# Attention and mixture of experts on one core: row maxima handed over in quarters, with a lead that grows from seven to twelve units

## The chip, the core and the metric

One core of a Trainium2 chip runs the whole kernel. The metric is the device time of one execution in microseconds (us), lower is better. Times inside an execution are counted from the first instruction.

## What is computed

The input x is 16 batches of 512 rows of 128 numbers. Per batch:

```python
x = x + attention(layernorm(x))        # 16 heads of 8, softmax over 512 keys, scale 1/sqrt(128)
x = x + experts(layernorm(x))          # 8 experts, the best 2 weighted, silu(gate) * up, down
```

The change touches the attention alone. Its softmax is `exp(scale * (q.k - max))`, where the maximum is that of a query's 512 scores.

## The kernel before

A batch has 16 heads, 8 pairs of heads, and 4 tiles of 128 rows. Its attention is done in 16 units (`UNITS`); a unit is four heads and one tile of keys, so units 0 to 3 do the first four heads, units 4 to 7 the next four, and so on. Units are counted through the program: unit 16 is the first of batch 1.

Every score is computed twice. First a *maximum*: `score_for_max` (L1096) puts the scores of a pair of heads for 128 queries into one of two buffers of `pair_ps` (TensorE, two matmuls), and VectorE takes the row maxima (`take_max`, L723, reduce at L730). A batch has 32 of these (`OPS`). Later `score` (L1112) computes the scores transposed, with two more rows in the operands: these rows hold the negative maxima, so that the shift is part of the product. ScalarE takes the exponential out of a ring of three PSUM slots (`ring_ps`, L1044), and `weigh` (L1123) multiplies with v. The probabilities of unit u are weighed in unit u+1.

Between the two stands the *handover* of the maxima, here for half a batch, 16 maxima, at a time:

- GpSimd splits them into two bfloat16 parts (L659, L662; `max_split`),
- TensorE transposes these (L1084), in a slot of the ring, and ScalarE copies the result out (L970; `maxT`),
- SyncE writes them to a scratch in device memory (L474), waits for it, and reads them back into the two extra rows of the query operand (`load_shift`, L471 to L480), in two transfers (L479).

The first score of unit 0 or 8 of a batch waits for the rows of its half (L1117).

The order on each engine is written out by hand: `ORDER` (L51 to L68) has one line per unit of a period of 16, and `jobs()` (L86) walks it for all batches. `s0` to `s3` are the scores of a unit, `m0` and `m1` two maxima, `w` weighs the unit before, `maxT0` and `maxT1` are the transposes of the halves, `x`, `q`, `k`, `v` normalise and project a later batch, `take` and `turn` bring out the result of four heads. Maxima run `LEAD` = 12 units ahead of the exponentials: there are two in each unit from unit -12 on, 24 before the first score, and none in the last 12 units.

SyncE issues nearly all transfers, in the order of its own loop over units g (L520 to L555): in one g the x of a later batch (`load_x`), then `load_shift`, then `put` (q or k parts of the next batch to device memory, six transfers), then `load_rows` (those of the next batch from device memory into the row buffers, four per half, `T_ROWS`), then x again for the residual (`x_all`), then expert weights. For batch 1, the parts of k are put at g = -2, its rows are loaded at g = -2 and 0, `x_all` at g = 1 and the `xin` of batch 3 at g = 3. For batch 2 each is 16 later. The rows wait for the k parts, which come from TensorE's k product (L1072, in line 12 of `ORDER`) over ScalarE (L958) and GpSimd (L569 to L579). SyncE stays in a wait until it is met, and everything behind it stays with it.

## Time and profile before

| | us |
|---|---|
| median of 3 runs | 1064.8 (1058.9 to 1064.91) |
| the profiled execution | 1063.82 |
| its span, first to last instruction | 1062.0 |
| first maximum on VectorE | 24.75 |
| first score | 52.81 |
| one batch in the middle | 42.96 |

The attention runs from the first score to about 750 us, the rest is experts. In the middle of the attention all batches take the same time to 0.05 us. TensorE has two clock levels, 1.2 and 2.4 GHz; the profile gives the granted clock as a share of the higher one (0.50 or 1.00, and between them where a window holds both). The profiled execution took 1.0 us less than the median, and its time stands 1.8 us above its span.

### The profile page before, as it was taken

The numbers are of one execution on the slowest core, as the hardware profiler recorded it, in microseconds if no ns is written. First come the engines' busy times: TensorE is split into PE (matmuls) and PEld (weight loads), VectorE is DVE, ScalarE is ACT, GpSimd is POOL, SyncE is SP. The second block draws the span as 40 slices with busy tenths as digits, with TensorE's granted clock in tenths as the row PEclk, the third lists the DMA queues.
The fourth block names the chain that finished last, engine by engine and source line by source line (L and its number), as shares of the span: only waits on it lengthen the run. The fifth ranks groups of instructions, "written<-read, shape, count | busy, mean of one in ns | idle before, by whom it ended". The sixth has DMA issues, their size and how long they took to land.

```text
span 1062.0 us, 18732 instructions
## 1 busy us (share of the span) xinstructions
PE 1012.0 (95%) x6056; PEld 446.0 (42%) x6056; DVE 919.9 (87%) x1436; ACT 804.1 (76%) x1553; POOL 414.6 (39%) x511
## 2 busy tenths in 40 slices
PE   3699999999999999999999999989899999999998
PEld 1123222222222222223222222223487788788786
DVE  3989999999999999999999998995588889877875
ACT  2078888888888888888888888777567766766654
POOL 5232232653223323323233331002266656655564
PEclk8589999999999999999999999999799999999999
DMA  5353562542534516335255252300431441343250
GB/s 134 79 100 78 126 127 62 108 86 62 111 81 92 111 40 129 84 65 113 61 111 93 51 106 74 55 13 2 160 137 45 179 170 45 146 170 115 77 179 20
DMA packets 72337, 100.84 MB, mean 95 GB/s; under 512 B 9712, under 2 KB 61680, under 8 KB 70192
## 3 DMA queue, kind: packets, MB, share of 16 engines
q1 hardware_dynamic: 71536, 98.93, 37.0%
q8 instruction: 48, 0.79, 0.3%
q10 hardware_dynamic: 704, 0.72, 0.2%
q14 instruction: 49, 0.40, 0.1%
HBM read 69.47 MB, written 30.15 MB: 94 GB/s over the span
## 4 chain that ended last, share of the span: by engine, by line
PE 77%; DVE 17%; issue 3%; ACT 1%; DMA 1%; SPq 0%; POOL 0%; ACTq 0%; DVEq 0%; POOLq 0%
PE pv_ps L1132 20%; PE ring_ps L1120 14%; DVE neg_max L730 13%; PE pair_ps L1107 9%; PE ring_ps L1139 4%; PE ring_ps L1141 4%; PE ring_ps L1140 4%; PE pair_ps L1092 3%; PE pv_ps L1212 3%; PE pv_ps L1214 3%; PE pv_ps L1213 3%; PE ring_ps L1069 2%; PE ring_ps L1072 2%; PE ring_ps L1076 2%; PE pair_ps L1139 1%
## 5 line engine op out<-in xcount | busy, mean ns | idle before, releaser
L730 DVE TENSOR_REDUCE neg_max<-pair_ps 128x2 f32<-128x1024 f32 x512 | 598.9, 1220 | 35.4 <-PE pair_ps L1107 32.7
L1044 ACT ACTIVATE probs<-ring_ps 128x512 f32<-128x512 f32 x1024 | 538.1, 603 | 92.5 <-PE ring_ps L1120 80.0
L1120 PE MATMUL ring_ps<-rows_all 50*128 50x512 bf16 x1024 | 281.0, 387 | 3.7 <-ACT probs L1044 1.5
L1132 PE MATMUL pv_ps<-probs,v_all 128*32 128x512 f32 x2048 | 277.4, 614 | 0.8 <-ACT ctxT L920 0.2
L1107 PE MATMUL pair_ps<-rows_all 48*128 48x512 bf16 x1024 | 231.2, 394 | 26.6 <-DVE neg_max L730 14.6
L1120 PEld LDWEIGHTS ring_ps<-rows_all 50*128 50x128 bf16 x1024 | 72.5, 94 | 271.1 <-ACT probs L1044 206.9
L601 POOL TENSOR_TENSOR gate_wgt<-gate_act,rows_all 128x512 f32<-128x512 f32 x88 | 113.5, 1292 | 107.0 <-ACT gate_act L999 106.9
L1107 PEld LDWEIGHTS pair_ps<-rows_all 48*128 48x128 bf16 x1024 | 52.2, 94 | 130.7 <-DVE neg_max L730 70.2
L659 POOL CAST max_split<-neg_max 128x32 bf16<-128x32 f32 x32 | 6.7, 209 | 254.5 <-DVE neg_max L730 254.5
L999 ACT ACTIVATE gate_act<-ring_ps 128x512 f32<-128x512 f32 x128 | 77.2, 603 | 12.4 <-PE ring_ps L1141 12.1
L1139 PE MATMUL ring_ps<-xnT_hi,w_gu_hi 128*128 128x512 f32 x192 | 80.7, 420 | 0.6 <-DVE hidden_lo L876 0.6
L1141 PE MATMUL ring_ps<-xnT_hi,w_gu_lo 128*128 128x512 f32 x192 | 75.9, 395 | 0.0
L1140 PE MATMUL ring_ps<-xnT_lo,w_gu_hi 128*128 128x512 f32 x192 | 75.8, 395 | 0.0
L1132 PEld LDWEIGHTS pv_ps<-probs,v_all 128*32 128x32 f32 x2048 | 40.9, 108 | 76.8 <-issue 70.4
L993 ACT CAST hidden_hi<-ring_ps 128x512 fp32r<-128x512 f32 x64 | 37.6, 588 | 46.7 <-DVE ring_ps L881 46.7
L993 ACT CAST hidden_hi<-pair_ps 128x512 fp32r<-128x512 f32 x64 | 37.7, 588 | 40.0 <-DVE pair_ps L881 40.0
L601 POOL TENSOR_TENSOR gate_wgt<-gate_act,v_all 128x512 f32<-128x512 f32 x40 | 51.6, 1292 | 35.5 <-ACT gate_act L999 35.5
L876 DVE TENSOR_TENSOR hidden_lo<-pair_ps,hidden_hi 128x512 fp32r<-128x512 f32 x64 | 44.1, 689 | 17.5 <-ACT hidden_hi L993 15.6
L876 DVE TENSOR_TENSOR hidden_lo<-ring_ps,hidden_hi 128x512 fp32r<-128x512 f32 x64 | 44.1, 689 | 13.5 <-ACT hidden_hi L993 11.9
L632 POOL TENSOR_SCALAR ln_var<-ln_mv 128x4 f32<-128x4 f32 x16 | 3.7, 233 | 123.6 <-DVE ln_mv L705 123.6
L1212 PE MATMUL pv_ps<-hidden_hi,w_down_hi 128*128 128x512 f32 x128 | 50.8, 397 | 1.1 <-DVE hidden_lo L876 1.0
L881 DVE TENSOR_TENSOR pair_ps<-pair_ps,gate_wgt 128x512 f32<-128x512 f32 x64 | 44.4, 694 | 7.4 <-PE pair_ps L1141 7.0
(125 smaller groups left out, 1281.6 us busy)
## 6 DMA issues: line engine op xcount, KB each, us to landing
rows_all<-route_scratch SPq DMA_DIRECT2D x11, 1536.0 KB, 10.9
q_scratch<-q_split SPq DMA_DIRECT2D x96, 128.0 KB, 2.4
rows_all<-q_scratch SPq DMA_DIRECT2D x62, 192.0 KB, 5.4
rows_all<-k_scratch SPq DMA_DIRECT2D x62, 192.0 KB, 6.0
k_scratch<-k_split SPq DMA_DIRECT2D x92, 128.0 KB, 2.4
v_all<-route_scratch SPq DMA_DIRECT2D x5, 1536.0 KB, 8.6
rows_all<-route_scratch SPq DMA_DIRECT2D x11, 512.0 KB, 7.5
xin<-n_L_attn_embeddings_dram SPq DMA_DIRECT2D x16, 256.0 KB, 8.0
```

The source lines that it names most:

```text
L601: nc.gpsimd.tensor_tensor(gate_wgt[:, m % 2], gate_act[:, m % 2], route_all[b % RRING][:, e], ALU.mult).then_inc(gate_wgt_done, 1)
L730: nc.vector.reduce_max(neg_max[:, half, :, pair, t], pair_of(("max", b, n)), AX.X, negate=True).then_inc(pair_taken, 1)
L876: nc.vector.tensor_tensor(hidden_lo[:, m % HRING], up_ps[m % 2], hidden_hi[:, m % HRING].bitcast(FP32), ALU.subtract).then_inc(hidden_lo_d ...
L999: nc.scalar.activation(gate_act[:, m % 2], gate_ps[m % 2], ACT.Silu).then_inc(gate_act_done, 1)
L1044: nc.scalar.activation(probs[:, g % 2, k % GH], slot(("score", b, k)), ACT.Exp, scale=SCALE).then_inc(probs_done, 1)
L1107: last = nc.tensor.matmul(pair_of(("max", b, n))[:, r], q_rows[b % 2][rows, half * HALF + pair, t * 128:(t + 1) * 128], k_rows[b % 2][rows ...
L1120: nc.tensor.matmul(slot(("score", b, GH * u + j)), k_rows[b % 2][rows, pair, t * 128:(t + 1) * 128], q_rows[b % 2][rows, pair, :], start=T ...
L1132: last = nc.tensor.matmul(pv_ps[32 * j:32 * j + 32, :], v_ext[b % 2][:, t, GH * grp + j], probs[:, u % 2, j], start=t == 0, stop=t == NT - 1)
L1139: nc.tensor.matmul(where, w_gu_hi[:, e, columns], x_hi, start=True, stop=False)
L1140: nc.tensor.matmul(where, w_gu_hi[:, e, columns], x_lo, start=False, stop=False)
L1141: return nc.tensor.matmul(where, w_gu_lo[:, e, columns], x_hi, start=False, stop=True)
L1212: nc.tensor.matmul(y_ps, w_down_hi[:, e], hidden_hi[:, m % HRING], start=e == 0, stop=False)
```

## The change

- Before the first score there are 14 maxima in place of 24: two in each of units -12 to -6, none in -5 to -1, two in each unit from 0 on. Ten units (6, 10, 14, 22, 26, 30, 38, 42, 46, 54) take a third one, right behind their second, so the lead is 12 units again from unit 54 on.
- The first three batches are handed over in quarters, 8 maxima each. The transpose of a quarter stands behind `s1` of the unit two after the one with its last maximum, its split is at that unit and its `load_shift` three units after it. The first score of units 0, 4, 8 and 12 of these batches waits for its quarter. Each transpose and each copy is of 32 rows in place of 64, a written quarter is 8 KB in place of 16.
- Later batches are handed over in halves as before.

By the numbers in the code, a quarter (batch, k) is transposed in unit T and needed in unit N: (0,0) -7 and 0; (0,1) 2 and 4; (0,2) 6 and 8; (0,3) 10 and 12; (1,0) 13 and 16; (1,1) 17 and 20; (1,2) 21 and 24; (1,3) 24 and 28; (2,0) 28 and 32; (2,1) 32 and 36; (2,2) 35 and 40; (2,3) 39 and 44.

```diff
-    LEAD = 12
+    LEAD, AHEAD = 12, 7
+    QUARTERED = 3
+    MORE_AT = (6, 10, 14, 22, 26, 30, 38, 42, 46, 54)
...
+    for g in range(-LEAD, UNITS * B):
+        for i in range(2):
+            count = (1 if g < AHEAD - LEAD or g >= 0 else 0) + (1 if i == 1 and g in MORE_AT else 0)
+            ops_at[g, i] = range(n, min(n + count, OPS * B))
...
+    turn_unit = {(b, k): unit_of_op[OPS * b + OPS // 4 * (k + 1) - 1] + 2 for b in range(QUARTERED) for k in range(4)}
...
+                if name == "s1":
+                    for (b, k), when in turn_unit.items():
+                        if when == g:
+                            yield "outmaxT", b, k
+                            yield "maxT", b, k
...
+    split_unit = {(b, k): turn_unit[b, k] - 2 if b < QUARTERED else UNITS * b + unit_of(f"maxT{k}") - 1 for b, k in piece_at}
+    shift_unit = {(b, k): turn_unit[b, k] + 1 if b < QUARTERED else UNITS * b + unit_of(f"maxT{k}") + 1 for b, k in piece_at}
...
+                    sp.wait_ge(maxT_done, n + 1)
+                    sp.dma_start(max_scratch[b % 2, half, quarters].rearrange("h j r (x c) -> (h j r x) c", c=128),
+                                 maxT[32 * quarters.start:32 * quarters.stop, half]).then_inc(max_written, 16)
+                    sp.wait_ge(max_written, 16 * (n + 1))
+                    sp.wait_ge(max_rows_in, 32 * n)
...
-                    if u % (UNITS // 2) == 0 and j == 0:
-                        pe.wait_ge(max_rows_in, 32 * (2 * b + u // (UNITS // 2) + 1))
+                    span = UNITS // pieces(b)
+                    if u % span == 0 and j == 0:
+                        pe.wait_ge(max_rows_in, 32 * (piece_at[b, u // span] + 1))
```

TensorE ahead of the first score, before the change. `pair_ps<-rows_all` is a maximum (two matmuls each), `max_split` the transpose of the handover, `w_qk` with `xnT` first the q and then the k product of batch 1, `ring_ps<-rows_all` scores:

```order
L1107 MATMUL pair_ps<-rows_all 128x512 x2
L1064 MATMUL ring_ps<-ident,xn 128x128 x4
L1107 MATMUL pair_ps<-rows_all 128x512 x10
L1069 MATMUL ring_ps<-xnT,w_qk 128x512
L1107 MATMUL pair_ps<-rows_all 128x512 x20
L1072 MATMUL ring_ps<-xnT,w_qk 128x512
L1107 MATMUL pair_ps<-rows_all 128x512 x4
L1084 MATMUL ring_ps<-ident_bf,max_split 64x128
L1107 MATMUL pair_ps<-rows_all 128x512 x12
L1120 MATMUL ring_ps<-rows_all 128x512 x3
```

The same place of the changed kernel:

```order
L1152 MATMUL pair_ps<-rows_all 128x512 x2
L1106 MATMUL ring_ps<-ident,xn 128x128 x4
L1152 MATMUL pair_ps<-rows_all 128x512 x10
L1111 MATMUL ring_ps<-xnT,w_qk 128x512
L1152 MATMUL pair_ps<-rows_all 128x512 x8
L1128 MATMUL ring_ps<-ident_bf,max_split 32x128
L1152 MATMUL pair_ps<-rows_all 128x512 x8
L1114 MATMUL ring_ps<-xnT,w_qk 128x512
L1166 MATMUL ring_ps<-rows_all 128x512 x3
```

The transpose stands behind 10 maxima and not 18, the k product behind 14 and not 16, the first score behind 14 and not 24.

SyncE at the turn from batch 0 to batch 1, before the change, from the last two of the eight row loads of batch 2. `max_scratch<-maxT` and `rows_all<-max_scratch` are the write and the two reads of a handover, here for the second half of batch 1 (needed in unit 24):

```order
L469 DMA rows_all<-q_scratch 48x2048
L469 DMA rows_all<-k_scratch 48x2048
L546 DMA x_all<-in_L_attn_embeddings_dram 128x4x128
L550 DMA w_raw<-in_L_ffn_gate_up_proj_dram 128x256
L551 DMA w_raw<-in_L_ffn_down_proj_dram 128x128
L439 DMA xin<-in_L_attn_embeddings_dram 128x4x128
L550 DMA w_raw<-in_L_ffn_gate_up_proj_dram 128x256
L551 DMA w_raw<-in_L_ffn_down_proj_dram 128x128
L474 DMA max_scratch<-maxT 64x128
L479 DMA rows_all<-max_scratch 2x2048 x2
```

The same place of the changed kernel, where the handover is quarter (1,1), needed in unit 20:

```order
L505 DMA rows_all<-q_scratch 48x2048
L505 DMA rows_all<-k_scratch 48x2048
L585 DMA x_all<-in_L_attn_embeddings_dram 128x4x128
L513 DMA max_scratch<-maxT 32x128
L518 DMA rows_all<-max_scratch 2x1024 x2
L589 DMA w_raw<-in_L_ffn_gate_up_proj_dram 128x256
L590 DMA w_raw<-in_L_ffn_down_proj_dram 128x128
L475 DMA xin<-in_L_attn_embeddings_dram 128x4x128
```

The handover now stands directly behind the row loads and `x_all`, ahead of the expert weights and of `xin`. At the same place one batch earlier the sequence is the same before and after the change: eight row loads of batch 1, `x_all`, `xin`, then a handover; before it is the second half of batch 0, needed in unit 8, after it is quarter (0,1), needed in unit 4.

## Rows read from the trace of the kernel before

**Rows 1.** Windows, one batch: length, busy (count) of PE, PEld, DVE, ACT, POOL; clock, DMA.

```profile
272.57:315.53 42.96, 42.65 (x291) 12.32 (x291) 40.49 (x49) 37.71 (x75) 13.56 (x19) 1.00 0.41 88
```

**Rows 2.** Lines of the same batch: busy us, mean ns, idle before and its releaser.

```profile
L730 DVE TENSOR_REDUCE neg_max<-pair_ps 128x2 f32<-128x1024 f32 x33 | 38.7, 1220 | 1.5 <-PE pair_ps L1107 1.3
...
L1107 PE MATMUL pair_ps<-rows_all 48*128 48x512 bf16 x64 | 14.2, 382 | 0.1
...
L1084 PE MATMUL ring_ps<-ident_bf,max_split 128*64 128x128 bf16 x2 | 0.5, 243 | 0.0
```

**Rows 3.** Timeline, 33 to 55 us: start, length, what, idle before it.

```profile
33.08 11.41 DVE L730 TENSOR_REDUCE neg_max<-pair_ps 128x2 f32<-128x1024 f32 x10 [0.99 <-PE pair_ps L1107]
33.18 0.61 POOL L573 CAST q_split<-qk_full 128x512 bf16<-128x512 f32 x1 [10.78 <-ACT qk_full L939]
33.82 3.77 SPq L450 DMA_DIRECT2D q_scratch<-q_split  x6
...
42.81 2.07 PE L1072 MATMUL ring_ps<-xnT,w_qk 128*128 128x512 f32 x2
...
46.13 0.26 ACT L970 COPY maxT<-ring_ps 64x128 bf16<-64x128 bf16 x1 [0.63 <-PE ring_ps L1084]
...
46.42 0.48 SPq L474 DMA_DIRECT2D max_scratch<-maxT  x1
...
48.15 0.56 SPq L479 DMA_DIRECT2D rows_all<-max_scratch  x2
48.16 1.15 POOL L579 TENSOR_TENSOR k_split<-qk_rest,k_split 128x512 bf16<-128x512 f32 x1
48.76 3.75 SPq L450 DMA_DIRECT2D k_scratch<-k_split  x6
```

**Rows 4.** Timeline of SyncE's queue: loads of batch 1 into the row buffers.

```profile
54.36 0.32 SPq L469 DMA_DIRECT2D rows_all<-q_scratch  x1
...
59.69 0.51 SPq L439 DMA_DIRECT2D xin<-n_L_attn_embeddings_dram  x1
```

**Rows 5.** Windows: end of those loads, clock, then a short idle of PE.

```profile
61.00:62.00 1.00, 0.83 (x6) 0.09 (x1) 0.42 (x1) 0.94 (x2) 1.00 (x2) 0.96 1.07 156
66.00:67.00 1.00, 0.96 (x10) 0.24 (x12) 0.82 (x1) 1.00 (x3) 0.00 (x0) 1.00 0.78 215
67.00:68.00 1.00, 1.00 (x11) 0.16 (x11) 1.00 (x2) 1.00 (x3) 0.00 (x0) 1.00 0.02 7
676.00:678.00 2.00, 0.61 (x4) 0.12 (x4) 2.00 (x7) 1.43 (x4) 0.00 (x0) 1.00 0.00 0
678.00:680.00 2.00, 1.89 (x12) 0.36 (x12) 2.00 (x3) 0.44 (x1) 0.00 (x0) 0.72 0.00 0
680.00:682.00 2.00, 2.00 (x10) 0.97 (x9) 1.86 (x11) 1.08 (x2) 0.31 (x2) 0.50 0.00 0
```

**Rows 6.** Transfers by line, page: KB each, median us to landing.

```profile
rows_all<-q_scratch SPq DMA_DIRECT2D x62, 192.0 KB, 5.4
...
xin<-n_L_attn_embeddings_dram SPq DMA_DIRECT2D x16, 256.0 KB, 8.0
```

**Rows 7.** Line L439, loads of x: us from issue to landing.

```profile
DMA to landing us min/median/max: 3.0/8.0/10.7
```

**Rows 8.** Tile max_scratch, handover of the maxima: us from issue to landing.

```profile
DMA to landing us min/median/max: 1.7/1.7/3.6
```

**Rows 9.** Timeline of TensorE: first score, unit 4 of batches 0 and 1.

```profile
52.81 1.05 PE L1120 MATMUL ring_ps<-rows_all 50*128 50x512 bf16 x3
...
65.77 0.38 PE L1120 MATMUL ring_ps<-rows_all 50*128 50x512 bf16 x1
...
108.74 0.38 PE L1120 MATMUL ring_ps<-rows_all 50*128 50x512 bf16 x1
```

**Rows 10.** Timeline of SyncE's queue: loads of batch 2 into the row buffers.

```profile
101.60 0.32 SPq L469 DMA_DIRECT2D rows_all<-q_scratch  x1
...
105.22 0.43 SPq L546 DMA_DIRECT2D x_all<-n_L_attn_embeddings_dram  x1
```

More of the change, by code:

```diff
@@ L77, in attention_moe_kernel, with pieces, half_and_quarters, earlier_piece @@
             JOBS.append((None, u + word.count("+") - word.count("-"), name))
+    ops_at, n = {}, 0
+    for g in range(-LEAD, UNITS * B):
+        for i in range(2):
+            count = (1 if g < AHEAD - LEAD or g >= 0 else 0) + (1 if i == 1 and g in MORE_AT else 0)
+            ops_at[g, i] = range(n, min(n + count, OPS * B))
+            n = ops_at[g, i].stop
+    unit_of_op = {n: g for (g, i), ns in ops_at.items() for n in ns}
+    def pieces(b):
+        return 4 if b < QUARTERED else 2
+    piece_at = {piece: n for n, piece in enumerate((b, k) for b in range(B) for k in range(pieces(b)))}
+    turn_unit = {(b, k): unit_of_op[OPS * b + OPS // 4 * (k + 1) - 1] + 2 for b in range(QUARTERED) for k in range(4)}
+    def half_and_quarters(b, k):
+        if pieces(b) == 2:
+            return k, slice(0, 2)
+        return k // 2, slice(k % 2, k % 2 + 1)
+    def earlier_piece(b, k):
+        half = half_and_quarters(b, k)[0]
+        return piece_at[b - 1, pieces(b - 1) // 2 * (half + 1) - 1]
     SLOTS, FIRST, LATE, EARLY = E * B, -56, 0, 2
@@ L96, in jobs @@
                     yield "score", g // UNITS, GH * (g % UNITS) + int(name[1:])
-                elif name[0] == "m" and name[1:].isdigit() and 0 <= g + LEAD < UNITS * B:
-                    yield "max", (g + LEAD) // UNITS, 2 * ((g + LEAD) % UNITS) + int(name[1:])
+                if name == "s1":
[3 more added lines that the diff above has]
+                            yield "maxT", b, k
+                if name[0] == "m" and name[1:].isdigit():
+                    for n in ops_at.get((g, int(name[1:])), ()):
+                        yield "max", n // OPS, n % OPS
                 elif name == "w" and 0 <= g - 1 < UNITS * B:
@@ L105, in jobs @@
                         yield name[:4], b, grp
+                elif "maxT" in name and period + BATCH_OF[name[-5:]] < QUARTERED:
+                    continue
                 elif name in BATCH_OF or name[:3] == "out":
@@ L117, in attention_moe_kernel @@
     T_STATS, T_Q, T_K = unit_of("stats"), unit_of("q"), unit_of("k")
-    T_SPLIT = tuple(unit_of(f"maxT{half}") - 1 for half in range(2))
+    split_unit = {(b, k): turn_unit[b, k] - 2 if b < QUARTERED else UNITS * b + unit_of(f"maxT{k}") - 1 for b, k in piece_at}
+    shift_unit = {(b, k): turn_unit[b, k] + 1 if b < QUARTERED else UNITS * b + unit_of(f"maxT{k}") + 1 for b, k in piece_at}
     T_LOAD_X = T_STATS - 13
@@ L121, in attention_moe_kernel @@
     T_ROWS = (T_PUT_K, -UNITS)
-    T_SHIFT = tuple(unit_of(f"maxT{half}") + 1 for half in range(2))
     T_LOAD_X1, T_X1 = 1, UNITS + 4
@@ L221, in attention_moe_kernel @@
             neg_max = sb("neg_max", [128, 2, 2, HALF, NT], FP32, one)
-            max_split = sb("max_split", [128, 2, SHIFTS, 2 * HALF * NT], BF16, one)
+            max_split = sb("max_split", [128, 2, 2, SHIFTS, HALF * NT], BF16, one)
             maxT = sb("maxT", [SHIFTS * 2 * HALF * NT, 2, 128], BF16, one)
@@ L523, in _ @@
                         load_x(b)
-                    for half in range(2):
-                        b = batch_at(g, T_SHIFT[half])
-                        if b is not None:
-                            load_shift(b, half)
+                    for b, k in piece_at:
+                        if shift_unit[b, k] == g:
+                            load_shift(b, k)
                     b = batch_at(g, T_PUT_Q)
@@ L966, in take_side @@
                     if kind == "maxT":
-                        act.wait_ge(maxT_ready, 2 * b + k + 1)
+                        half, quarters = half_and_quarters(b, k)
+                        rows = slice(32 * quarters.start, 32 * quarters.stop)
+                        act.wait_ge(maxT_ready, piece_at[b, k] + 1)
                         if b > 0:
-                            act.wait_ge(max_written, 16 * (2 * b + k - 1))
-                        nc.scalar.copy(maxT[:, k], where[0:64, 0:64].bitcast(BF16)).then_inc(maxT_done, 1)
+                            act.wait_ge(max_written, 16 * (earlier_piece(b, k) + 1))
+                        nc.scalar.copy(maxT[rows, half], where[rows, 0:64].bitcast(BF16)).then_inc(maxT_done, 1)
                 act.wait_ge(weights_in, 32)
@@ L1079, in fill_side @@
                     if kind == "maxT":
-                        pe.wait_ge(max_split_done, 2 * b + k + 1)
+                        half, quarters = half_and_quarters(b, k)
+                        rows = slice(32 * quarters.start, 32 * quarters.stop)
+                        pe.wait_ge(max_split_done, piece_at[b, k] + 1)
                         if b == 0:
@@ L1083, in fill_side @@
                         wait_slot(pe, (kind, b, k))
-                        nc.tensor.transpose(where[0:64, 0:64].bitcast(BF16), max_split[:, k].rearrange("q j n -> q (j n)"),
+                        nc.tensor.transpose(where[rows, 0:64].bitcast(BF16),
+                                            max_split[:, half, quarters].rearrange("q h j n -> q (h j n)"),
                                             ident_bf[:]).then_inc(maxT_ready, 1)
```

42 lines of the change are left out of this document (21 added, 21 removed).

## The prediction

> **What bounds the kernel now.** Read the windows by batch first. In a batch from the middle TensorE is busy for 42.65 of 42.96 us, VectorE for 40.49, ScalarE for 37.71 [rows 1]. So TensorE is the bound of the attention with VectorE close behind, and of the reduces, 1.17 us each (38.7 / 33), only 1.5 us are lost to waiting [rows 2]. What the change can win lies elsewhere: in the timeline of the first 53 us, where TensorE does maxima only and VectorE sets the pace with 11.41 / 10 = 1.14 us each [rows 3], until the first score at 52.81 [rows 9]. Read then SyncE's queue and the DMA windows at the turn of the first batches [rows 4, 5, 10]: each time 2 MB of rows and x keep the transfer engines full for over ten us. Whoever issues behind them waits.
>
> **The change, part by part.**
>
> *First score (A).* The six maxima ahead of the q product are untouched; the seventh starts at 33.08 [rows 3]. The eighth ends at 33.08 + 2 x 1.14 = 35.4. GpSimd now splits the maxima first: of the 1.6 us from the last reduce of the half (33.08 + 11.41 = 44.5) to ScalarE's copy at 46.13 [rows 3], which hold splits, transpose and waiting, I give the splits a third, 0.5. So the q split, at 33.18 before, starts at 35.9, 2.7 later. TensorE transposes behind the tenth maximum and ScalarE has copied by 36.8. But SyncE has the q parts in front: their issue ended at 33.82 + 3.77 = 37.6 and now ends at 40.3. Then write and reads as in the half: 46.42 to 48.15 for the write [rows 3], a transfer of 1.7 us for the reads [rows 8], 3.7 in all with issue. First score at about 44.1 in place of 52.81: -8.7. The k product is not in its way: behind 14 maxima it starts at 42.81 - 2 x 1.14 = 40.5 and takes 2.1.
>
> *Unit 4 (B).* Before, its first score came at 65.77 [rows 9], 13.0 us behind the first one, the larger part at half clock (full clock in the window from 61 on [rows 5]). Now TensorE gets there at 44.1 + 13.0 = 57.1 and must wait for quarter (0,1). SyncE issues this quarter behind the eight row loads of batch 1, `x_all` and `xin`. Those start when the k parts are written. Before: k product 42.81, last k part done 48.16 + 1.15 = 49.31 (6.5 later), put ended 48.76 + 3.75 = 52.51, rows from 54.36 (1.85 later), issue over at 60.20, transfer engines empty at 66.8 (share 0.78 in the window from 66, 0.02 in the next), 12.4 behind the first row load [rows 3 to 5]. Now: 40.5, 47.0, 47.6 (one issue of 0.6 behind the last part), rows from 49.5, issue over at 55.3, engines empty at 49.5 + 12.4 = 61.9. Does the quarter's write wait for that? A load of x takes 3.0 us from issue to landing at best, and 8.0 in the median, where it stands behind rows [rows 7]; a handover takes 1.7 mostly and 3.6 at worst [rows 8]. So I let the write stand in line. Behind the drained queue the write needs another 0.9 and the reads 1.7: rows at 64.5. Unit 4 then starts at 64.5 against 65.77 before, with 7.4 us of waiting: A + B = -8.7 + 7.4 = -1.3. An error in A cancels here, since the loads and not TensorE set unit 4. Bounds -4 (x loads not in front) and +2.
>
> *Clock.* After a stretch in which PE was busy for 0.61 of 2.00 us, the granted clock fell to 0.72 and 0.50 in the next two windows of 2 us: (0.28 + 0.50) x 2 = 1.6 us of full-speed work lost [rows 5]. Two long idle stretches (this and the next) cost 2 x 1.6 = 3.2; bounds 0 and 6.
>
> *Quarters (0,2), (0,3) (C).* They have two units, less the half unit that `s1` and the transpose take: some 1.7 x 42.96 / 16 = 4.6 us. The handover needs 0.25 on TensorE, 0.26 on ScalarE behind an allowance of 0.6 for the exponentials queued there, 1.7 for the write, 0.55 to issue the reads and 1.7 for their landing: 5.1 [rows 2, 3, 8]. 0.5 each: +1.0; bounds 0 and 3. Here the size of the write does not help: the Trainium skill, in "DMA: Bandwidth & Descriptors", section "Anatomy of one DMA", gives a transfer about 2.0 us whatever its size, plus its bytes. With 2.0 in place of 1.7 for both transfers C would be +2.2, an estimate from that page; the measured 1.7 is nearer to this kernel's queue, and I keep it.
>
> *Quarter (1,1) (D).* It is transposed in unit 17 and needed in unit 20, whose first score came at 108.74 [rows 9]. The row loads of batch 2 start at 101.60, and `x_all` is issued by 105.65 [rows 10]; the write now stands right behind it. Rows and `x_all` are 8 x 192 + 256 = 1792 of the 2048 KB that took 12.4 us [rows 4 to 6]: 12.4 x 1792 / 2048 = 10.9, so drained at 112.5, rows of the quarter at 115.1 with the same 2.6. Before, the half needed in unit 24 had ample time. +6.3, all on TensorE, which has nothing else in its queue; bounds 2 and 8.
>
> *Quarter (2,1) (E).* Same place, one batch later, but `load_shift` is at g = 33, ahead of `x_all` (-1.6), and the put of k no longer waits behind a handover (46.42 to 48.71 in the half, -2.3 [rows 3]). 6.3 - 3.9 = 2.4: +2.4; bounds 0 and 6.3. The other quarters have their handover clear of the loads, or four and more units.
>
> *Ten maxima inside the attention (F).* Before they cost VectorE's pace in A. Now they cost TensorE 14.2 / 64 = 0.22 each if the two matmuls run side by side, 0.44 if not [rows 2]; three in a batch also fill VectorE: 40.49 + 3 x 1.17 = 44.0 against 42.96 [rows 1], but in batches 0 and 1 the waits of B and D give VectorE time to spare. I take 0.33: +3.3. Bounds 2.2 and, at VectorE's full price, 11.7.
>
> *Six more transposes (G).* 0.25 each on TensorE [rows 2]: +1.5; their copies (0.26 [rows 3]) go beside TensorE, since ScalarE has 5 us free per batch, and so do the splits on GpSimd. Bounds 0 and 3.
>
> Sum: -1.3 + 3.2 + 1.0 + 6.3 + 2.4 + 3.3 + 1.5 = +16.4, and 1063.8 + 16.4 = 1080.2. The lead is 12 again at unit 54 and the end is unchanged. The profiled execution is 1.0 below the median of the runs, which is within their scatter; I keep 1080.
>
> **Rivals.**
>
> *The small write passes the loads (ends not slower).* If the write and the reads of a quarter land within their usual 1.7 us whatever is queued ahead, nothing stalls at units 4 and 20 beyond C. For it: the transfer is 8 KB, and the typical landing is 1.7 [rows 8]. Against it: the x loads' 8.0 for 3.0 [rows 7]. The time: A -8.7, three short waits as in C +1.5, F with VectorE as the limit in two batches +4, G +1.5: -1.7, 1062.1. It decides wherever the write lands less than 5 us behind its issue at 55.3. The Trainium skill, in the same page's section "Queues, rings and completion order", has a ground for it: completion isn't first-in first-out for one issuing engine, because a transfer that uses few of the 16 engines can finish ahead of one that uses all. No run here shows it yet for the handover.
>
> *VectorE is the limit after all.* If each of the ten maxima costs its full 1.17 us, F is 11.7 and the sum 16.4 - 3.3 + 11.7 = +24.8: 1088.6. For it: 40.49 of 42.96 busy. Against it: the waits in B and D.
>
> *No wait shows (the gain stays).* The handover is quicker than I think, loads start earlier, C to E vanish: -8.7 + 2.2 = -6.5, 1057.3. Against it the whole queue [rows 4, 10].
>
> That the first score doesn't come earlier at all (handover at 50) would change B's wait but not unit 4's start, so it ends where the forecast does.
>
> **How the numbers follow.** A measurement of this kernel can tell about 1%, 10.6 us, from no change. Forecast 0.62 (1080, own range 1070 to 1090; 0.02 of it under 1%), the passing write 0.20 (1062.1), VectorE 0.10 (1088.6), gain stays 0.08 (1057.3; 0.03 of it better than 1%). Slower by over 1%: 0.60 + 0.10 = 0.70; within: 0.02 + 0.20 + 0.05 = 0.27; faster: 0.03. The range goes from 1061, to take in the passing write, to 1090, for VectorE.
>
> **What would show it.** First score at 43 to 46, and not 53 (A). In the waits, TensorE at its score line released by a transfer, with idle stretches of 5 to 9 us near 57 to 65 and again near 110 (B, D), a clock of 0.50 right behind each, a small one two batches on (E). The write of quarter (0,1) issued near 55 and landing 6 or more us later. Batches from the fourth on at 42.96 us each. I am wrong if unit 4 starts before 62, if that write lands within 3 us, or if the batches with extra maxima, less their waits, take over 45 us.

## The result, and the profile after

The change makes the kernel slower: 1089.54 us (median of 4 runs, 1087.42 to 1097.15) against 1061.93 (4 runs, 1058.9 to 1064.91), ratio 1.0273 [1.0209, 1.0337]. Forecast were 1080 and a range of 1061 to 1090. The profiled execution took 1087.42 us, 23.6 more than that of before, and so did its span (1085.6 for 1062.0).

The trace says where. For each unit I take the start of its first score after the change less that of before. A jump of this difference is time lost (or won) at that unit, and TensorE is so full that little of it is won back before unit 224; a "step" is such a jump.

| unit | 0 | 4 | 8 | 16 | 20 | 32 | 44 | 48 | 64 | 224 | 255 |
|---|---|---|---|---|---|---|---|---|---|---|---|
| after, less before (us) | -8.74 | -0.74 | +4.23 | +6.66 | +11.10 | +14.79 | +18.48 | +21.50 | +23.57 | +23.57 | +23.59 |

The gain is there at unit 0 and gone at unit 4; another 24 us are lost by unit 60, and then nothing more. A batch from the middle takes the same 42.96 us as in [rows 1]:

```profile
509.03:551.99 42.96, 42.65 (x292) 12.32 (x290) 40.50 (x49) 37.72 (x74) 13.54 (x19) 1.00 0.42 82
```

The timeline up to the first score, which answers to [rows 3] and to the first of [rows 9] (start, length, what, idle before it):

```profile
32.95 9.14 DVE L770 TENSOR_REDUCE neg_max<-pair_ps 128x2 f32<-128x1024 f32 x8 [0.99 <-PE pair_ps L1152]
...
36.19 0.26 ACT L1012 COPY maxT<-ring_ps 32x128 bf16<-32x128 bf16 x1 [3.20 <-PE ring_ps L1128]
36.45 3.77 SPq L486 DMA_DIRECT2D q_scratch<-q_split  x6
...
40.26 0.60 SPq L513 DMA_DIRECT2D max_scratch<-maxT  x1
...
42.21 0.55 SPq L518 DMA_DIRECT2D rows_all<-max_scratch  x2
...
44.07 1.03 PE L1166 MATMUL ring_ps<-rows_all 50*128 50x512 bf16 x3 [1.56 <-DMA rows_all<-max_scratch]
```

The quarter's copy is ready at 36.45, but its write is issued at 40.26, behind the six issues of the q parts.

SyncE's queue at the turn to batch 1, answering to [rows 4], and the landing of the handovers, to [rows 8]:

```profile
49.42 0.32 SPq L505 DMA_DIRECT2D rows_all<-q_scratch  x1
...
53.51 0.51 SPq L475 DMA_DIRECT2D xin<-n_L_attn_embeddings_dram  x1
54.06 0.50 SPq L513 DMA_DIRECT2D max_scratch<-maxT  x1
63.34 0.55 SPq L518 DMA_DIRECT2D rows_all<-max_scratch  x2
```

```profile
DMA to landing us min/median/max: 1.3/1.7/9.3
```

The 8 KB write of quarter (0,1), behind 2 MB of rows and x, took 9.3 us to land; SyncE issued the reads then. TensorE's timeline at these two units answers to the other [rows 9]:

```profile
53.23 0.23 PE L1128 MATMUL ring_ps<-ident_bf,max_split 128*32 128x128 bf16 x1 [1.63 <-POOL max_split L703]
...
58.48 0.60 PE L1152 MATMUL pair_ps<-rows_all 48*128 48x512 bf16 x2
65.03 0.60 PE L1166 MATMUL ring_ps<-rows_all 50*128 50x512 bf16 x1 [5.95 <-DMA rows_all<-max_scratch]
...
119.84 0.39 PE L1166 MATMUL ring_ps<-rows_all 50*128 50x512 bf16 x1 [2.39 <-DMA rows_all<-max_scratch]
```

And the windows behind, answering to [rows 5] (columns as in [rows 1]):

```profile
59.00:61.00 2.00, 0.08 (x1) 0.00 (x0) 1.23 (x1) 0.49 (x1) 0.00 (x0) 1.00 1.05 125
61.00:63.00 2.00, 0.00 (x0) 0.00 (x0) 0.00 (x0) 0.00 (x0) 0.00 (x0) 1.00 0.69 178
63.00:65.00 2.00, 0.00 (x0) 0.00 (x0) 0.00 (x0) 0.00 (x0) 0.00 (x0) 0.73 0.01 4
65.00:67.00 2.00, 1.97 (x9) 0.48 (x13) 0.91 (x1) 1.33 (x3) 0.00 (x0) 0.50 0.00 0
...
73.00:75.00 2.00, 2.00 (x15) 0.32 (x7) 0.61 (x2) 0.53 (x2) 0.00 (x0) 0.71 0.00 0
```

TensorE stands still for 6 us, and its granted clock is at half for the first 9 us behind that (0.50 up to 73, 0.71 in the window from there). The waits of TensorE, from 40 to 235 us (total, times, longest):

```profile
PE ring_ps L1166 <- DMA rows_all<-max_scratch: 10.4, 4, 5.9
PE ring_ps L1128 <- POOL max_split L703: 4.4, 3, 1.9
PE pair_ps L1152 <- DVE neg_max L770: 4.1, 8, 0.7
...
PE ring_ps L1166 <- ACT v_all L1004: 1.1, 1, 1.1
```

Besides the transfers, three causes stand here that the sum had priced low or not at all: waits of transposes for their split, of maxima for a pair buffer, of a score for the ring. The experiments take these apart.

### The profile page after: what moved, and what is told of

It reads as the page before. It is cut to its first block, busy times and chain, and to the rows that moved or that the text cites. A ratio compares the mean times of both kernels' runs of the same rounds, so it can differ in the third digit from the quotient of the medians.

```text
span 1085.6 us, 18806 instructions
## 1 busy us (share of the span) xinstructions
PE 1017.4 (94%) x6062; PEld 445.8 (41%) x6062; DVE 920.4 (85%) x1436; ACT 808.0 (74%) x1559; POOL 416.4 (38%) x523
## 4 chain that ended last, share of the span: by engine, by line
PE 76%; DVE 13%; DMA 4%; issue 3%; SPq 2%; ACT 2%; POOL 1%; ACTq 0%; DVEq 0%; POOLq 0%
PE pv_ps L1178 20%; PE ring_ps L1166 14%; PE pair_ps L1152 9%; DVE neg_max L770 9%; PE ring_ps L1185 4%; PE ring_ps L1187 4%; PE ring_ps L1186 4%; PE pv_ps L1258 3%; PE pv_ps L1260 2%; PE pair_ps L1137 2%; PE pv_ps L1259 2%; DMA max_scratch<-maxT 2%; PE ring_ps L1114 2%; PE ring_ps L1111 1%; PE pair_ps L1185 1%
## 5 line engine op out<-in xcount | busy, mean ns | idle before, releaser
L1166 PE MATMUL ring_ps<-rows_all 50*128 50x512 bf16 x1024 | 283.7, 389 | 16.1 <-DMA rows_all<-max_scratch 10.4
L1152 PE MATMUL pair_ps<-rows_all 48*128 48x512 bf16 x1024 | 230.0, 391 | 26.8 <-DVE neg_max L770 13.9
L1166 PEld LDWEIGHTS ring_ps<-rows_all 50*128 50x128 bf16 x1024 | 72.5, 94 | 286.1 <-ACT probs L1086 203.9
L701 POOL CAST max_split<-neg_max 128x32 bf16<-128x32 f32 (+1 forms) x38 | 7.8, 205 | 302.0 <-DVE neg_max L770 302.0
L916 DVE TENSOR_TENSOR hidden_lo<-pair_ps,hidden_hi 128x512 fp32r<-128x512 f32 x64 | 44.1, 689 | 17.5 <-ACT hidden_hi L1035 15.6
L916 DVE TENSOR_TENSOR hidden_lo<-ring_ps,hidden_hi 128x512 fp32r<-128x512 f32 x64 | 44.1, 689 | 13.5 <-ACT hidden_hi L1035 12.0
L1260 PE MATMUL pv_ps<-hidden_hi,w_down_lo 128*128 128x512 f32 x128 | 50.5, 394 | 0.0
```

Of the source, the lines that this page charges most:

```text
L916: nc.vector.tensor_tensor(hidden_lo[:, m % HRING], up_ps[m % 2], hidden_hi[:, m % HRING].bitcast(FP32), ALU.subtract).then_inc(hidden_lo_d ...
L1152: last = nc.tensor.matmul(pair_of(("max", b, n))[:, r], q_rows[b % 2][rows, half * HALF + pair, t * 128:(t + 1) * 128], k_rows[b % 2][rows ...
L1166: nc.tensor.matmul(slot(("score", b, GH * u + j)), k_rows[b % 2][rows, pair, t * 128:(t + 1) * 128], q_rows[b % 2][rows, pair, :], start=T ...
```

## The experiments

The time of one execution scatters by over 1% (before: 1058.31 to 1072.99 us), while the differences of first scores repeat from trace to trace (unit 0 in the kernels that keep order and queue of the start: -8.57 to -9.03). So single runs are read by these differences (L1166 and its likes), and only the two kernels at the end, which came close to before, were timed in several runs. A difference can also hold a stretch at half clock, and these do not all repeat; where one bears on a step, its times are given.

| run | us | first score less before: unit 0 | unit 4 | 20 | 44 | 64 | 224 |
|---|---|---|---|---|---|---|---|
| changed kernel | 1087.42 | -8.74 | -0.74 | +11.10 | +18.48 | +23.57 | +23.57 |
| e1 quarters alone | 1067.45 | -0.08 | +2.90 | +5.27 | +7.97 | +7.97 | +7.96 |
| e8 quarters alone, behind `s3` | 1063.02 | -0.26 | +0.94 | +1.84 | +2.95 | +2.95 | +2.97 |
| e2 rows behind | 1073.71 | -8.80 | -7.07 | -1.65 | +5.71 | +11.86 | +11.85 |
| e11 x behind | 1084.61 | -9.03 | -2.21 | +7.91 | +15.55 | +20.64 | +20.71 |
| e3 other queue | 1094.88 | -10.44 | -2.84 | +10.31 | +26.91 | +33.08 | +33.07 |
| e6 half reduce | 1072.16 | -8.58 | -6.89 | -2.10 | +4.66 | +11.58 | +11.58 |
| e12 half product | 1075.50 | -8.74 | -7.04 | -2.37 | +4.08 | +9.53 | +9.54 |
| e7 third spaced | 1073.61 | -8.57 | -6.89 | -2.51 | +5.49 | +11.76 | +11.77 |
| e5 four in quarters | 1086.42 | -8.58 | +0.04 | +9.39 | +16.89 | +24.49 | +24.53 |
| e4 places | 1114.10 | -8.99 | -7.26 | +0.49 | +6.46 | +10.48 | +49.68 |
| e9 two batches | 1067.46 | -8.83 | -7.78 | -0.80 | +4.73 | +4.74 | +4.76 |
| e10 one batch | 1066.47 | -8.85 | -7.17 | +5.15 | +5.26 | +5.27 | +5.34 |

Before took 1063.14 us beside e1 to e4, 1072.99 beside e5 to e8, a median of 1060.61 (11 runs) beside e9 to e11 and 1064.23 beside e12.

### The quarters alone (e1), and where their transposes stand (e8)

```diff
-    LEAD, AHEAD = 12, 7
+    LEAD, AHEAD = 12, 12
-    MORE_AT = (6, 10, 14, 22, 26, 30, 38, 42, 46, 54)
+    MORE_AT = ()
```

> The three batches in quarters, but with 24 maxima ahead of the first score and none added later, as before the change. It prices six more transposes and smaller handovers alone. Theory (the quarters themselves are cheap, the loss is in the queue and in the added maxima): the first score at 52.8 +- 0.5 as before, no wait of the score line for a transfer over 0.5 us, the attention ends 1 to 4 us later than before. Rival (the quarters cost most of what is left): 8 us or more later.

Without an early start and without third maxima e1 is 7.97 us behind by unit 44, twice the 4 us that I had allowed. Of these, 1.23 us stand at units 4 and 5, where no transpose is near: the granted clock is at half there until 67.4, and was until 61.1 before the change. The window of e1 (columns as in [rows 1]):

```profile
65.00:67.00 2.00, 2.00 (x12) 0.13 (x4) 0.89 (x1) 0.33 (x2) 0.00 (x0) 0.50 0.36 72
```

The other 6.74 us are the quarters. In batch 1 they come in steps of 1.45 behind line 1 of `ORDER`, 0.60 behind line 5, 0.73 behind line 9 and none behind line 13, and in batch 2, which has transposes in lines 1 and 5 alone, in the same 1.45 and 0.60. In line 1 the transpose follows v into the ring of three slots, and the next score waits for ScalarE's copy of v:

```profile
106.19 0.23 PE L1128 MATMUL ring_ps<-ident_bf,max_split 128*32 128x128 bf16 x1
106.35 0.39 PE L1152 MATMUL pair_ps<-rows_all 48*128 48x512 bf16 x2
107.56 0.39 PE L1166 MATMUL ring_ps<-rows_all 50*128 50x512 bf16 x1 [0.82 <-ACT v_all L1004]
```

e8 is e1 with the transposes behind the last score of their unit:

```diff
-                if name == "s1":
+                if name == "s3":
```

> The kernel with quarters alone (24 maxima ahead, no third ones: 1067.45 us, 7.97 us behind at unit 64), with the transposes behind the fourth score of their unit and not behind the second. Theory: a transpose costs what the ring of three slots makes a score wait, and beside v in line 1 two side jobs follow each other in it (steps 1.45 to 1.50); behind the fourth score v has been copied out, so the steps of line 1 fall below 0.8 and the total at unit 64 to 3 to 6 us: 1063 to 1065.5. Rival: each transpose with its copy costs its own time wherever it stands: total stays 7 to 9 at unit 64, time within 1.5 us of 1067.45.

The total at unit 64 falls from 7.97 to 2.95, the step of line 1 from 1.45 to 0.50. Without units 4 and 5 (0.61 us here, at half clock until 64.7) the transposes cost 2.34 us in place of 6.74. TensorE's waits of e1 from 54 to 235 us are 3.7 us, all for ScalarE: 2.2 for the copy of v, 0.8 for exponentials, 0.7 for the copy of the normalised x; those of e8 name nothing.

So a transpose costs little by its own 0.25 us and much by the slot of the ring that it takes from a score. For line 1 the wait shows this; for lines 5 and 9, where the named waits are 0.2 to 0.4 us each, it is in part argued.

### The loads behind the handovers (e2), and the x alone (e11)

e2 issues the row loads of batches 1 to 3 behind the handovers of quarters 1 and 2 of the batch before, and x and weights later:

```diff
-    T_LOAD_X1, T_X1 = 1, UNITS + 4
-    T_WEIGHTS, T_PARTS = UNITS + 2, 3 * UNITS + 3
...
+    T_LOAD_X1, T_X1 = 4, UNITS + 4
+    T_WEIGHTS, T_PARTS = UNITS + 10, 3 * UNITS + 3
...
-                    for half in range(2):
-                        b = batch_at(g, T_ROWS[half])
-                        if b is not None:
+                    for b, half in rows_unit:
+                        if rows_unit[b, half] == g:
                             load_rows(b, half)
...
```

> The changed kernel, with the row loads of batches 1 to 3 issued behind the handovers of quarters 1 and 2 of the batch before, and the loads of x and of the expert weights moved behind those. Theory (a quarter stands in line behind those loads on SyncE's queue): the write of quarter (0,1) lands within 2 us, units 4, 20 and 36 start without a wait for a transfer, the clock stays at 1.00 from about 53 us on, and the end comes 12 to 16 us earlier than that of the changed kernel: +8 to +12 on the kernel before. Rival (the handover itself is too slow for two units): unit 4 still waits 3 us or more, and less than 6 us are gained.

Unit 4 now starts 7.07 us earlier than before and not 0.74; the long waits for handovers are gone, and with them the half clock behind unit 4:

```profile
65.00:67.00 2.00, 1.93 (x13) 0.37 (x13) 2.00 (x2) 1.80 (x5) 0.00 (x0) 1.00 0.00 0
```

The clock is not at 1.00 from 53 us on, as I had expected: it is at half from 53.4 to 56.8, behind a wait of 1.74 us for a split, and from 186.5 to 190.0. From unit 44 on 11.7 to 12.8 us are saved; the other steps stay, but for those of units 46 and 47 (3.04 us for 1.98), which hold the second of these stretches, and the kernel is still behind before by 11.86 us at unit 64. So the queue and the clock were about half of the 23.6.

e11 moves `x_all` and `xin` alone:

> The changed kernel with the two loads of x (x_all and xin, 256 KB each) issued behind the handover of quarter (0,1), (1,1) and (2,1), and the row loads left in front. Theory: the write stands in line behind the bytes that were issued before it, 12.4 us for 2048 KB, so 512 KB less in front let it land 3.1 us earlier at quarter (0,1): rows at 61.9, unit 4 at 62 and not 65.0, the idle stretch before it 2.5 to 3.5 us and not 5.95; at unit 20 (256 KB less in front) the wait falls from 2.39 to 0.5 to 1.2. Rival: the write waits for something else in the queue (its own issue order or a fixed delay behind any load): unit 4 stays within 1 us of 65.0.

```profile
53.49 0.30 SPq L513 DMA_DIRECT2D max_scratch<-maxT  x1
61.90 0.53 SPq L518 DMA_DIRECT2D rows_all<-max_scratch  x2
```

Half of what I expected: the write landed at 61.90, 1.4 us earlier and not 3.1, and TensorE's wait fell from 5.95 to 4.76. At unit 20 it fell from 2.39 to 1.37, where 0.5 to 1.2 were expected. In both kernels the write of quarter (0,1) landed 0.2 us behind the last load that was issued before it: here the last row load at 61.70, in the changed kernel `xin` at 63.17. So it does stand in line, but I had priced x by its bytes. In the changed kernel the windows of one us show (columns as in [rows 1]) that the last stretch, where x is moved, runs at nearly twice the rate of the rows:

```profile
59.00:60.00 1.00, 0.08 (x1) 0.00 (x0) 0.88 (x1) 0.49 (x1) 0.00 (x0) 1.00 0.85 108
60.00:61.00 1.00, 0.00 (x0) 0.00 (x0) 0.34 (x1) 0.00 (x0) 0.00 (x0) 1.00 1.24 142
61.00:62.00 1.00, 0.00 (x0) 0.00 (x0) 0.00 (x0) 0.00 (x0) 0.00 (x0) 1.00 1.15 293
```

A quarter of the bytes was 1.4 of the 13.9 us from the first row load (49.42) to the reads: bytes alone do not measure the line.

### The handover on ScalarE's queue (e3)

The write of the quarters is issued by ScalarE right behind its copy, and the reads by ScalarE between exponentials:

```diff
-                        if shift_unit[b, k] == g:
+                        if shift_unit[b, k] == g and b >= QUARTERED:
                             load_shift(b, k)
...
+                        if b < QUARTERED:
+                            act.wait_ge(maxT_done, piece_at[b, k] + 1)
+                            nc.scalar.dma_start(max_scratch[...], maxT[rows, half]).then_inc(max_written, 16)
...
```

> The changed kernel, with write and reads of the quarters issued from ScalarE's queue, nothing else moved; the loads of rows and x on SyncE's queue stay where they are. Theory (first in, first out within a queue): the write of quarter (0,1) lands in 1.5 to 4 us in the midst of the row loads, and the wait at unit 4 falls from 6 to under 2 us. Rival (the transfer engines are full, whichever queue asks): the write lands when the loads are through, near 62 us, and the wait stays at 5 us or more.

```profile
52.56 0.31 ACTq L1015 DMA_DIRECT2D max_scratch<-maxT  x1
57.87 0.54 ACTq L1028 DMA_DIRECT2D rows_all<-max_scratch  x2
...
62.93 0.10 PEld L1187 LDWEIGHTS ring_ps<-rows_all 50*128 50x128 bf16 x1 [4.64 <-DMA rows_all<-max_scratch]
```

The write lands 5.3 us behind its issue, not 9.3, but this does not show that a second queue passes the line. It was issued at 52.56, when five of the ten loads were out and not all ten, and it landed between the fourth of them (57.53) and the fifth (58.30). The reads were issued when all ten were out; they took another 5 us and let TensorE go on at 62.93, just behind the landing of the last load (62.85). And ScalarE, which now stands in the waits that SyncE stood in, is late with exponentials (9.5 us in three waits for the write, the longest 6.0). The granted clock also falls to half in three later stretches (108.8 to 119.0, 166.8 to 177.1, 207.8 to 211.2), where that of the changed kernel stays at 1.00. The first score is 1.7 us earlier still, since the q parts are no longer in front of the write (36.48 for 40.26), but the whole is 9.5 us worse than the changed kernel at unit 64. The Trainium skill, "DMA: Bandwidth & Descriptors", section "Issuing engines are not separate DMA queues", says that transfers from all engines run on the same 16 DMA engines and interleave, and that another issuing engine saves only the time of issue. This run agrees with the second part: write and reads stood in line behind the loads that SyncE had issued before them.

### What a third maximum costs (e4, e6, e12, e7)

e4 spreads the ten third maxima over ten batches, one each in lines 6, 8, 9, 10, 12, 14, 1, 3, 5 and 15, with all batches in quarters and rows behind:

```diff
-    QUARTERED = 3
-    MORE_AT = (6, 10, 14, 22, 26, 30, 38, 42, 46, 54)
+    QUARTERED = 16
+    MORE_AT = tuple(UNITS * j + u for j, u in enumerate((6, 8, 9, 10, 12, 14, 1, 3, 5, 15)))
```

> As the run with the row loads behind the handovers, for all batches, with all batches in quarters and the ten added maxima one per batch in the first ten batches, in ten different lines of the period (6, 8, 9, 10, 12, 14, 1, 3, 5, 15). Theory (an added maximum costs where it stands: TensorE is in order and has two buffers, VectorE needs 1.2 us for each): a step of 0.8 to 1.2 us against the kernel before at most of the ten places. Rival (three in a batch overfill VectorE, one does not: 40.5 + 1.2 of 43.0): 0.4 or less at each place. Four transposes per batch to the end, by either: 0.2 to 0.5 us more per batch.

Most of them still cost 0.7 to 1.2 us: 1.03 at unit 8, 1.17 at 25, 1.07 at 96. Where a transpose falls into the same place, the two are not to be told apart. Spread out they are not absorbed. The transposes, which this moves through other lines too, cost most at units 131 and 132, 3.45 and 2.35 us: a wait of 2.86 us for the split, and half clock from 432.1 to 439.0 behind it. And they cost far more than the 0.2 to 0.5 us a batch that I had expected: in batches 11 to 13, which have no third maximum, it is 2.38 us a batch, in the steps of e1 (1.45, 0.60 and 0.73), and at unit 224 e4 is 49.68 us behind.

e6 is e2 with the third maxima reduced over 256 of the 512 keys (the rest of these rows is left out), e12 has their products over the same 256 keys too:

```diff
+                    keys = S // 2 if OPS * b + n in third else S
-                    nc.vector.reduce_max(neg_max[:, half, :, pair, t], pair_of(("max", b, n)), AX.X,
+                    nc.vector.reduce_max(neg_max[:, half, :, pair, t], pair_of(("max", b, n))[:, :, 0:keys], AX.X,
```

> The kernel of the run with row loads behind the handovers (1073.7 us), but each of the ten third maxima is taken by VectorE over the first 256 of the 512 keys alone (this part of the computation is left out; TensorE still writes all scores). Theory: a third maximum costs what VectorE needs for it, since TensorE has two pair buffers and stands behind the reduces: a full reduce is 1.17 us, a half one about 0.6, so the steps of 1.03 to 1.07 (units 8, 16, 24, 32, 40, 48, 56) and 0.74 (12, 28, 44) fall by about 0.55 each, and the time by 4 to 5.5 us, to 1068 to 1070. Rival: TensorE's own work and order set them (two more matmuls of 0.22 to 0.44 and their loads): the steps stay within 0.2 us and the time within 1.5 us of 1073.7.

> As the run with half reduces (1072.2 us), and TensorE's two products for each of the ten third maxima are over the same first 256 of the 512 keys (the other half of these scores is left out). Theory: where the half reduce changed nothing (steps of 0.74 at units 12, 28, 44 and 1.07 at 16 and 32), TensorE's own 0.43 us for the two products is the larger part, one behind the other; halved, these steps fall by 0.2 to 0.25 each, to 0.5 and 0.85, and the steps of 0.50 at units 8, 24 and 56 to 0.3. Rival: they come from what stands around the third maximum in the order (a score or a weighing that is late), not from its work: the steps stay within 0.1 us. The time itself differs by 2 us at most, and by the scatter of single runs it decides nothing.

Neither theory holds everywhere. Half the reduce halves the step where the third maximum stands in line 6 (units 8, 24, 56: 1.03 to 0.50), though not at unit 40 (1.03 to 0.97), and e6 is 1.05 us ahead of e2 at unit 44; it then loses 1.4 more at unit 46, where its clock is at half from 183.6 to 190.4 (e2's from 186.5 to 190.0), so the time says little. In lines 10 and 14 it changes nothing (12: 0.74 and 0.74; 16 and 32: 1.07 and 1.07), nor does half the product (0.76, 1.07, 1.07; it takes 0.1 off at 28, 40 and 44). TensorE's timeline in unit 15 shows why, first e2, then e12:

```profile
91.55 1.01 PE L1153 MATMUL pair_ps<-rows_all 48*128 48x512 bf16 x4
92.39 0.38 PE L1167 MATMUL ring_ps<-rows_all 50*128 50x512 bf16 x2
93.47 0.39 PE L1153 MATMUL pair_ps<-rows_all 48*128 48x512 bf16 x2 [0.69 <-DVE neg_max L771]
```

```profile
90.91 0.90 PE L1156 MATMUL pair_ps<-rows_all 48*128 48x512 bf16 x4
91.64 0.38 PE L1170 MATMUL ring_ps<-rows_all 50*128 50x512 bf16 x2
92.83 0.39 PE L1156 MATMUL pair_ps<-rows_all 48*128 48x512 bf16 x2 [0.80 <-DVE neg_max L773]
```

There are two pair buffers. The third maximum goes into one of them at once, so the next maximum needs the buffer of the one *before* the third, whose full reduce of 1.2 us is still to come. Halving the third frees nothing there: TensorE gains 0.1 and waits 0.1 longer. A third pair buffer, which would test this reading, was not tried.

e7 puts the third maximum behind `s2`, between the first and the second of its unit:

```diff
...
+                if name == "s2":
+                    for n in ops_at.get((g, 2), ()):
+                        yield "max", n // OPS, n % OPS
```

> The kernel of the run with row loads behind the handovers (1073.7 us), with each third maximum not right behind the second of its unit but behind the third score of the unit, between the first maximum and the second. Theory: three reduces in a row overrun two buffers; with other work between them VectorE's spare 2.5 us in a batch can be used, and a step falls from 1.03 to 0.4 to 0.7 us: the time falls by 3 to 6 us, to 1068 to 1071. Rival: in a unit of 2.69 us VectorE has no room for a third reduce of 1.17 us wherever it stands (40.49 of 42.96 us busy): the steps keep their size, time within 1.5 us of 1073.7.

The steps are 0.85 at most places in place of 0.74 to 1.07, and the total is the same (+11.76 for +11.86). The rival stands: in these units there is no room for a third one in either of the two orders.

### The first batch in halves (e5)

```diff
-    QUARTERED = 3
+    QUARTERED = 4
```

> The changed kernel with batch 3 in quarters too, nothing else. In the changed kernel the first scores fall behind those of before by 1.98 us at unit 46 and by 0.96 at unit 53, where batch 3 is the first to be handed over in halves. Theory: these two come from the halves, whose transposes stand in the old lines while the maxima still lag a unit or two; in quarters they go, and two or three quarter transposes of about 1 us each (as in the lines 1, 5 and 9 of the batches before) come in their place: no step above 1.5 us at units 44 to 48, total within 2 us of the changed kernel's (1085.5 to 1089.5). Rival: the third maxima at 42 and 46 make them, whatever the handover is: the steps at 46 and 53 stay, and with the new transposes the time rises by 2 to 4 us.

The steps of the changed kernel at 46 (1.98) and 53 (0.96) go. In their place units 51 and 52 bring 3.16 and 1.25, more than I had expected of any: the quarter's transpose in unit 50 waits 2.85 us for its split, and the clock is at half from 212.7 to 216.1 behind that. So the theory is right on the halves and wrong on the price of what replaces them. The step of 1.98 at unit 46 in the changed kernel is such a wait too, as its timeline at unit 45 shows:

```profile
196.91 0.21 POOL L701 CAST max_split<-neg_max 128x32 bf16<-128x32 f32 x1 [13.98 <-DVE neg_max L770]
...
197.49 0.24 PE L1128 MATMUL ring_ps<-ident_bf,max_split 128*64 128x128 bf16 x1 [1.91 <-POOL max_split L703]
```

The lead is twelve units again only at 54, so the last maxima of batch 3's halves come in units 44 and 52 and not 43 and 51, while the transposes stand in their old lines.

### The trade with all of this mended (e9, e10)

Both have the rows behind, transposes behind `s3`, and a lead that is back at twelve before the first batch in halves needs it:

```diff
-    QUARTERED = 3
-    MORE_AT = (6, 10, 14, 22, 26, 30, 38, 42, 46, 54)
+    QUARTERED = 2
+    MORE_AT = (6, 8, 9, 10, 14, 20, 22, 24, 25, 26)
```

and in e10 `QUARTERED = 1` with the third maxima in units 2 to 11.

> The row loads behind the handovers as before, transposes of the quarters behind the fourth score of their unit, two batches in quarters (0 and 1), and the ten third maxima at units 6, 8, 9, 10, 14, 20, 22, 24, 25, 26, so that the lead is 12 units again when batch 2, the first in halves, has its last maximum before its transpose. Theory: first score 8.7 earlier; ten third maxima of 0.85 to 1.05 give 9.5 back; eight quarter transposes 2.5 to 3; halves of batch 2 nothing, since the step at unit 46 came from a last maximum that was one unit late. So 3 to 4 us behind before at unit 64, no waits for transfers, no step above 1.8: time within 1% of before, 1061 to 1068. Rival: the halves behind a grown lead cost whatever the order (2 to 4 us at units 30 to 37), or third maxima in neighbouring units cost more than alone (1.2 and more each): 1068 to 1075.

> As the run with two batches in quarters, but only batch 0 is, and the ten third maxima stand in the ten units 2 to 11, so that batch 1 goes in halves. Theory: first score 8.7 earlier, four transposes 1.5 to 2, third maxima in neighbouring units cost VectorE's excess over a unit, 3 x 1.17 = 3.5 against 2.69, 0.85 to 1.05 each: 1 to 3 us behind before at unit 32: 1060 to 1066. Rival: the maxima of batch 1 start at unit 6, and its rows, loaded behind the handovers, are not there yet: a wait of 2 to 8 us at TensorE's maxima, 1066 to 1074.

The halves cost nothing any more (+4.73 at unit 32, +4.73 at 44), which bears out the reading of e5's place. In e9 the third maxima and eight transposes give back the whole start and 5 us more. In e10 that reading does not hold: from unit 4 to unit 8 it loses 8.1 us (e9, with fewer third maxima there: 0.9), and its clock is at half from 64.4 to 74.6, where that of e9 stays at 1.00:

```profile
60.00:64.00 4.00, 2.97 (x23) 0.83 (x16) 4.00 (x5) 3.15 (x7) 0.41 (x2) 1.00 1.05 168
68.00:72.00 4.00, 3.52 (x17) 0.47 (x16) 3.21 (x3) 1.68 (x3) 0.00 (x0) 0.50 0.35 89
```

These 10.2 us at half clock are 5.1 us of work at full clock, an estimate from these times, and about what e10 is behind at unit 64 (5.27). So without this stretch its trade would be about even. The rival, a wait for the rows of batch 1, does not show: TensorE's waits for transfers from 43 to 150 us are two, of 1.4 and 1.2 us, both for handovers of batch 0. Timed, e9 stands at 1.0063 [1.0033, 1.0092] of before and e10 at 1.0042 [1.0013, 1.0070]: some 20 us better than the changed kernel, and still not faster than before. No version that I ran with an early first score was ahead of before at unit 224.

## Why the prediction missed

The direction, the two places of the transfers and their cause were as forecast; the size was not, and 1080 fell short by 9.5 us. Of these, 7.2 come from the terms of the sum (23.6 for 16.4), several of which were mis-sized, in both directions; 2.1 come from the profiled execution, which is the fastest of the four. The step that failed first of all is F, the price of a third maximum, and behind it G, that of a transpose. By the steps of the changed kernel:

| term | predicted | measured | from |
|---|---|---|---|
| A + B, start and unit 4 | -1.3 | -0.74 | difference at unit 4 |
| clock | +3.2 | +3.45 | units 5 and 6 |
| C + G, transposes | +2.5 | +5.36 | the other steps of units 7 to 37, with 0.33 of unit 12 |
| D, unit 20 | +6.3 | +2.35 | units 20 and 21, less e2's -0.26 |
| E, unit 36 | +2.4 | +0.50 | units 36 and 37, less e2's +0.58 |
| F, ten maxima | +3.3 | +9.50 | units 8 to 56, 0.74 to 1.07 each, unit 12 with e2's 0.74 |
| halves of batch 3 | none | +2.94 | units 46 and 53 |
| small steps | none | +0.21 | units 38 to 63 |
| sum | +16.4 | +23.57 | unit 64; span: +23.6 |

*A and B* held: first score 44.07 for 44.1, unit 4 at 65.03 for 64.5, the write in line behind the loads. The rival that it passes them fell. The Trainium skill, "DMA: Bandwidth & Descriptors", section "Queues, rings and completion order", allows a transfer that uses few of the 16 engines to finish ahead of one that uses all; here a write of 8 KB behind 2 MB took 9.3 us where it takes 1.3 to 1.7 by itself.

*Clock*: the size held by luck, the places didn't. Behind the idle stretch of 5.95 us the clock was at half for 9 us of work, where I had counted two windows of 2 us [rows 5]. Behind the 2.39 us at unit 20 it did not fall, but it did, from 53.7 to 57.1, behind the wait of 1.63 us for a split in unit 2; there the wait at unit 4, which the loads set, covers it.

*D and E* failed in one way. The transfer at unit 20 was as worked out (rows in 13.9 us behind the first row load, 119.84 less 105.99, for 13.5), but I held TensorE's arrival and the loads at the distance that they had before. The half clock, F and G delayed TensorE by 8.7 us up to unit 20, less the wait, and the loads by only 4.4 (105.99 for 101.60):

```profile
105.99 0.32 SPq L505 DMA_DIRECT2D rows_all<-q_scratch  x1
...
110.70 0.50 SPq L513 DMA_DIRECT2D max_scratch<-maxT  x1
118.08 0.53 SPq L518 DMA_DIRECT2D rows_all<-max_scratch  x2
```

Four us of the wait were paid already. At unit 36 it is the same: row loads 10.4 us later than before (153.98 for 143.56), TensorE by over 16. *C* needed hardly a wait: 0.23 us at unit 12, none at unit 8; the two writes landed in 2.3 and 1.3 us, for the 1.7 that I took.

*F* is the step that cost most, 9.5 us for 3.3. I took 0.33 us for TensorE's two products and thought VectorE's part covered by the waits of B and D. The products take 0.43, one behind the other (windows from unit 41 to 44, first before, then e7, where one third maximum is all that differs: PE busy 7.05 for 6.62 us).

```profile
166.11:172.81 6.70, 6.62 (x53) 1.83 (x49) 5.87 (x7) 6.16 (x12) 0.00 (x0) 1.00 0.20 55
```

```profile
170.71:178.30 7.59, 7.05 (x55) 1.95 (x51) 7.04 (x8) 6.19 (x12) 0.00 (x0) 1.00 0.41 108
```

And a wait at unit 4 gives nothing to a maximum at unit 6: with two buffers VectorE's reduces are due within the unit. The 4.1 us of TensorE's waits for VectorE's reduces, in the list of waits above, lie on top: with the ten products, 4.3 us, they make 8.4 of the 9.5. The prediction's own third sign of being wrong, a batch of over 45 us less its waits, came true with this: from first score to first score batch 1 took 51.1 us, 48.7 less its wait of 2.39, and 48.7 in e2, which has no such wait. The upper bound of 11.7, which was the rival "VectorE is the limit", was nearer than my value, and its total of 1088.6 nearer than mine; but a third maximum cost 0.95 and not 1.17, and that total was made up of other terms too.

*G* failed on what a transpose occupies: I priced the 0.25 us on TensorE, and not the slot in a ring of three (e1, e8). *The halves of batch 3* were not in the sum: I read "the lead is 12 again at unit 54" and did not ask where the last maxima of batch 3 fall.

## What to carry to other kernels

Work moved out of a stage that one engine paces (1.14 us a maximum here) into one where another is full is not paid at its share of that engine: with two buffers and an order written by hand it costs nearly the same again (0.95 us), so the trade was void before any wait came in. Price an instruction that is put into such an order by the slots that it takes from its neighbours, and try it in more than one place; the same transposes cost 6.7 us or 2.3. And when delays add up along one queue, work out each later wait against the delayed arrival, not against that of before.
